# Per-position head attention and four-bit feed-forward tail, rebuilt with other operations and another order

## The diff under test

The attention no longer rotates: queries and keys belong to the same position, so the rotation cancels in their product. Channels lie on the partitions. TensorE makes the keys from weight columns shifted by one head at a time, VectorE multiplies them with the queries straight from PSUM, and TensorE sums the eight channels of each sub-head with a matrix of ones. These products are plain float32, no longer split in high and low parts. GpSimd leaves the attention except for two small operations. The four-bit grid is made from a square that ScalarE computes and two VectorE passes; ScalarE centres x for the first quantizer, VectorE reads the up projection from PSUM. Most tiles exist once for each row, the order of all engines is new, and function tables of ScalarE are loaded by small calls of their own. The grid of the weights, made at 20 to 60 us, uses the same quantizer. The five weight blocks of this attention leave the tensor that is split in high and low parts, and the rotation table is no longer loaded.

```diff
+    def dve_absmax(self, dve, src):
+        dve.tensor_reduce(self.am[:, :], src, AX.X, ALU.max, apply_absolute_value=True).then_inc(self.step, 1)
     def dve_scale(self, dve, k, src):
-        if k:
-            self.wait_out(dve, k - 1)
-        dve.tensor_reduce(self.am[:, :], src, AX.X, ALU.max, apply_absolute_value=True).then_inc(self.step, 1)
+        self.dve_absmax(dve, src)
         dve.wait_ge(self.step, self.at(k, 1))
+        dve.tensor_scalar(self.st[:, :], self.am[:, :], TIE_UP / 6.0, 1e-12, ALU.mult, ALU.max)
         dve.tensor_scalar(self.sc[:, :], self.am[:, :], 1.0 / 6.0, 1e-12, ALU.mult, ALU.max).then_inc(self.step, 1)
         dve.wait_ge(self.step, self.at(k, 2))
-        dve.reciprocal(self.rs[:, :], self.sc[:, :]).then_inc(self.step, 1)
+        dve.reciprocal(self.rs[:, :], self.st[:, :]).then_inc(self.step, 1)
...
-    def dve_power(self, dve, k):
-        self.wait_divided(dve, k)
-        if k:
-            self.wait_out(dve, k - 1)
-        dve.tensor_scalar(self.power[:, :, :].bitcast(I32), self.v[:, :, :].bitcast(I32), EXPONENT, None,
-                          ALU.bitwise_and).then_inc(self.step, 1)
-        dve.wait_ge(self.step, self.grid_at(k, 1))
-        dve.tensor_scalar(self.round[:, :, :], self.power[:, :, :], 1.0, TO_HALVES, ALU.max, ALU.mult)\
-            .then_inc(self.step, 1)
...
+    def act_square(self, act, k):
+        act.wait_ge(self.step, self.at(k, 4 + self.f))
+        act.activation(self.sq[:, :, :], self.v[:, :, :], ACT.Square, scale=math.sqrt(self.STEP))\
+            .then_inc(self.squared, 1)
+    def dve_round(self, dve, k, sign=ALU.subtract):
+        dve.wait_ge(self.squared, k + 1)
+        dve.scalar_tensor_tensor(self.sum[:, :, :], self.sq[:, :, :], self.BASE, self.v[:, :, :],
+                                 ALU.add, sign).then_inc(self.step, 1)
+        dve.wait_ge(self.step, self.at(k, 5 + self.f))
+        dve.scalar_tensor_tensor(self.v[:, :, :], self.sq[:, :, :], self.BASE, self.sum[:, :, :],
+                                 ALU.add, ALU.subtract).then_inc(self.step, 1)
...
+    def dve_x_divide(self, dve, c):
+        r, k, n = c % 2, c // 2, P // BLK
+        q = self.QX[r]
+        dve.wait_ge(self.xc_done, c + 1)
+        q.dve_absmax(dve, self.blocks(self.xc[r]))
+        dve.wait_ge(self.rstd_done, c + 1)
+        dve.wait_ge(q.step, q.at(k, 1))
+        for j in range(CT):
+            ins = dve.tensor_scalar(q.sc[:, j * n:(j + 1) * n], q.am[:, j * n:(j + 1) * n],
+                                    self.r6[:, r, j:j + 1], 1e-12, ALU.mult, ALU.max)
+        ins.then_inc(q.step, 1)
+        dve.wait_ge(q.step, q.at(k, 2))
+        dve.reciprocal(q.st[:, :], q.sc[:, :]).then_inc(q.step, 1)
+        dve.wait_ge(q.step, q.at(k, 3))
+        dve.scalar_tensor_tensor(q.rs[:, :].rearrange("p (t b) -> p t b", t=CT),
+                                 q.st[:, :].rearrange("p (t b) -> p t b", t=CT), 6.0 * TIE_DOWN,
+                                 self.r6[:, r, :].unsqueeze(2).to_broadcast([P, CT, n]), ALU.mult, ALU.mult)\
+            .then_inc(q.step, 1)
+        q.divide(dve, k, self.blocks(self.xc[r]))
...
+    def dve_x_round(self, dve, c):
+        r, k = c % 2, c // 2
+        wait(dve, self.x_turned, c - 1 if c >= 2 else 0)
+        self.QX[r].dve_round(dve, k, ALU.add)
+        self.QX[r].out(dve, k, self.QX[r].sum[:, :, :])
...
+    def act_silu(self, act, c, j):
+        act.wait_ge(self.gu_ready, CT * c + j + 1)
+        wait(act, self.h_done, CT * (c - 2) + j + 1 if c >= 2 else 0)
+        act.activation(self.SG[c % 2][:, j, :], self.g_banks[j][:, 0:INTER], ACT.Silu).then_inc(self.silu_done, 1)
+    def dve_h(self, dve, c):
+        r, k = c % 2, c // 2
+        for j in range(CT):
+            dve.wait_ge(self.silu_done, CT * c + j + 1)
+            dve.tensor_tensor(self.H[r][:, j, :], self.SG[r][:, j, :], self.u_banks[j][:, 0:INTER], ALU.mult)\
+                .then_inc(self.h_done, 1)
+        dve.wait_ge(self.h_done, CT * (c + 1))
+        self.QH[r].dve_scale(dve, k, self.blocks(self.H[r]))
+        self.QH[r].divide(dve, k, self.blocks(self.H[r]))
+    def act_h_square(self, act, c):
+        self.QH[c % 2].act_square(act, c // 2)
+    def dve_h_round(self, dve, c):
+        wait(dve, self.h_turned, 2 * (c - 1) if c >= 2 else 0)
+        self.QH[c % 2].dve_round(dve, c // 2)
...
+    def pe_turn_h(self, pe, c, made):
+        r = c % 2
+        self.QH[r].wait_out(pe, c // 2)
+        pe.wait_ge(self.silu_done, CT * made)
+        wait(pe, self.ht_done, 2 * c)
+        for n, (bank, a) in enumerate(self.h_at):
             for j in range(CT):
-                ins = pe.transpose(self.h_banks[n][0:KT[n], j * P:(j + 1) * P],
-                                   self.HQ[:, j, n * P:n * P + KT[n]], self.env.ident)
-            ins.then_inc(self.h_turned, 1)
+                ins = pe.transpose(bank[0:KT[n], a + j * P:a + (j + 1) * P],
+                                   self.HQ[r][:, j, n * P:n * P + KT[n]], self.env.ident)
+            if n:
+                ins.then_inc(self.h_turned, 1)
 
...
+    def pe_query(self, pe, c):
+        pe.wait_ge(self.xt_done, c + 1)
+        pe.matmul(self.m_banks[c][:, CN:], self.env.wdiff[:, 0:P], self.XT[:, c, :], start=True, stop=True)\
+            .then_inc(self.q_ready, 1)
+    def act_query(self, act, c):
+        act.wait_ge(self.q_ready, c + 1)
+        act.activation(self.Q[:, c, :], self.m_banks[c][:, CN:], ACT.Copy, scale=float(1.0 / SD ** 0.25)).then_inc(self.q_done, 1)
+    def pe_keys(self, pe, c, n):
+        u = HEADS // 2 * c + n
+        wait(pe, self.multiplied, u - 1)
+        bank = self.k_banks[n % 2]
+        for i in range(2):
+            a = P + (2 * n + i) * HD
+            ins = pe.matmul(bank[:, i * CN:(i + 1) * CN], self.env.wdiff[:, a:a + P], self.XT[:, c, :], start=True, stop=True)
+        ins.then_inc(self.k_ready, 1)
+    def dve_multiply(self, dve, c, n):
+        u = HEADS // 2 * c + n
+        if n == 0:
+            dve.wait_ge(self.q_done, c + 1)
+        dve.wait_ge(self.k_ready, u + 1)
+        wait(dve, self.scored, HEADS // 2 * (c - 1) + n + 1 if c else 0)
+        dve.tensor_tensor(self.PD[:, 2 * n:2 * n + 2, :], self.k_banks[n % 2][:, :].rearrange("p (i n) -> p i n", i=2),
+                          self.Q[:, c, :].unsqueeze(1).to_broadcast([P, 2, CN]), ALU.mult).then_inc(self.multiplied, 1)
+    def pe_score(self, pe, c, n):
+        pe.wait_ge(self.multiplied, HEADS // 2 * c + n + 1)
+        if n == 0:
+            pe.wait_ge(self.v_done, c + 1)
+        sc = self.m_banks[c][:, 0:CN].rearrange("p (t s g) -> p t s g", t=CT, s=HEADS)
+        for s in (2 * n, 2 * n + 1):
+            for t in range(CT):
+                ins = pe.matmul(sc[:, t, s, :], self.PD[:, s, t * P:(t + 1) * P], self.env.sub_sum[:, :],
+                                start=True, stop=True)
+        ins.then_inc(self.scored, 1)
...
-            dve.tensor_tensor(self.RC[:, t, :], self.q_banks[t][:, 0:2 * P], self.env.rope1[:, t, 0, :], ALU.mult)
-            dve.tensor_tensor(self.RS[:, t, :], self.q_banks[t][:, 2 * P:], self.env.rope1[:, t, 1, :], ALU.mult)\
-                .then_inc(self.cos_done, 1)
...
-    def pool_rope(self, pool, c):
-        pool.wait_ge(self.cos_done, CT * (c + 1))
-        wait(pool, self.multiplied, c)
-        wait(pool, self.pool_multiplied, c)
-        pool.tensor_tensor(self.QK[:, :, :], self.RC[:, :, :], self.RS[:, :, :], ALU.add).then_inc(self.roped, 1)
...
-    def pool_multiply(self, pool, c):
-        pool.wait_ge(self.roped, c + 1)
-        wait(pool, self.soft, 5 * (c - 1) + 2 if c else 0)
-        self.multiply(pool, c, 1).then_inc(self.pool_multiplied, 1)
...
-    def dve_scores(self, dve, c, t):
-        dve.wait_ge((self.multiplied, self.pool_multiplied)[t], c + 1)
-        sc = self.SC[:, :, :].rearrange("p a m -> p (a m)")
-        dve.tensor_reduce(sc[:, t * P:(t + 1) * P], self.PD[:, t * P:(t + 1) * P, :], AX.X, ALU.add)\
-            .then_inc(self.soft, 1)
...
+    def dve_values(self, dve, c, t):
+        if t == 0:
+            dve.wait_ge(self.v_done, c + 1)
+            dve.wait_ge(self.weighed, 2 * c + 2)
+        v = self.V2[:, c, t, :, :]
+        v = bass.AP(v.tensor, v.offset, [v.ap[0], (HD, HEADS), (1, HD), (HD, HEADS)])
+        dve.tensor_tensor(
+            self.PV[:, t, :, :].rearrange("p (n e) s -> p n e s", n=HEADS),
+            self.W[:, t * HEADS:(t + 1) * HEADS, :].unsqueeze(2).to_broadcast([P, HEADS, HD, HEADS]), v, ALU.mult)\
+            .then_inc(self.pv_done, 1)
...
+    def act_table(self, act, func):
+        act.wait_ge(self.load.filled, 1)
+        act.activation(self.env.spare[:, :], self.env.rms_eps[:, :], func)
...
+        fp4.pe_gate_up(pe, 0, 0, 0)
+        pe.wait_ge(moe.added, 4)
+        fp4.pe_gate_up(pe, 0, 1, 0)
+        self.pe_keep(pe, 1, 8)
         fp4.pe_turn_x(pe, 1)
         self.pe_keep(pe, 1, 2)
+        fp4.pe_gate_up(pe, 1, 0, 0)
+        fp4.pe_gate_up(pe, 1, 1, 0)
```

(182 more changed lines are left out.)

627 lines of the change are left out of this document (218 added, 409 removed).

## The computation

```python
q, k = _rotary(x @ Wq), _rotary(x @ Wk)        # same position: 16 sub-heads of 8 channels
...
scores = jnp.einsum('bsnd,bsmd->bsnm', q, k) / HEAD_DIM ** 0.25
aw = jax.nn.softmax(scores, axis=-1)           # over the 8 heads
...
a = attn1 - lam * attn2
rms = jax.lax.rsqrt(jnp.mean(a * a, axis=-1, keepdims=True) + EPS)
...
scale = jnp.maximum(jnp.max(jnp.abs(xb), axis=-1, keepdims=True) / 6.0, 1e-12)   # blocks of 16
idx = jnp.searchsorted(_MID, jnp.abs(xb / scale))
q = _GRID[idx] * jnp.sign(xb / scale) * scale  # grid 0, .5, 1, 1.5, 2, 3, 4, 6
```

## Where the time went without the edit

| | before |
|---|---|
| time, median of 2 runs | 296.81 us (293.44 to 300.18) |
| profiled execution | 293.7 us |
| span of the slowest core in it | 291.9 us |
| cores in it | 286.2 to 291.9 us |
| VectorE busy over the span | 221.0 us (76%), 507 instructions |
| TensorE busy | 233.9 us (80%), 1290 instructions |
| ScalarE busy | 124.0 us (42%) |
| GpSimd busy | 112.5 us (39%) |

### Profiler output for the unedited kernel

One profiled execution on the slowest core, in us unless ns is written; L12 is line 12 of the kernel. 1 busy time (PEld: TensorE's weight loads), 2 busy tenths in 40 slices (PEclk: granted clock), 3 DMA queues, 4 the chain that ended last, 5 costly groups with the idle time before them and its releaser, 6 DMA issues.

```text
span 291.9 us, 3968 instructions; the slowest of 8 cores (286.2 to 291.9 us)
## 1 busy us (share of the span) xinstructions
PE 233.9 (80%) x1290; PEld 176.8 (61%) x1290; DVE 221.0 (76%) x507; ACT 124.0 (42%) x275; POOL 112.5 (39%) x116
## 2 busy tenths in 40 slices
PE   0238599879999987999999899977998891197893
PEld 0135487768888986888788778853356540153353
DVE  2588999999854437464759837897996899998992
ACT  1466486557553013224478757744312210314311
POOL 1395947587653026101725424550003652300000
PEclk9999879999986557657599959999999798579999
DMA  6999100000000000000000000000000000000001
GB/s 137 309 341 317 42 3 0 0 2 2 2 0 1 2 0 0 0 3 0 0 2 0 1 1 2 0 0 2 0 0 1 2 0 0 0 0 1 2 1 36
DMA packets 3677, 8.88 MB, mean 30 GB/s; under 512 B 366, under 2 KB 1947, under 8 KB 3528
## 3 DMA queue, kind: packets, MB, share of 16 engines
q1 hardware_dynamic: 3656, 8.62, 9.5%
HBM read 8.36 MB, written 0.26 MB: 30 GB/s over the span
## 4 chain that ended last, share of the span: by engine, by line
PE 41%; DVE 33%; issue 10%; POOL 6%; ACT 4%; DMA 4%; SPq 1%; POOLq 0%; DVEq 0%; ACTq 0%
PE bank L91 10%; PE bank L92 7%; PE bank L93 7%; DMA load_fc<-in_fc1T 4%; PE bank L743 4%; DVE moe_act L564 3%; PE bank L526 3%; DVE diff_value_products L1325 2%; PE bank L766 2%; PE bank L765 2%; PE bank L764 2%; POOL moe_act_lo L581 2%; DVE moe_gated L556 1%; DVE diff_a L1347 1%; DVE fp_h_v L924 1%
## 5 line engine op out<-in xcount | busy, mean ns | idle before, releaser
L581 POOL TENSOR_TENSOR moe_act_lo<-moe_act,moe_act_hi 128x256 fp32r<-128x256 f32 x68 | 53.9, 804 | 63.4 <-ACT moe_act_hi L575 63.4
L91 PE MATMUL bank<-moe_xh,fc1h 128*128 128x256 f32 x136 | 47.5, 349 | 1.8 <-DVE moe_gated L556 1.7
L564 DVE SCALAR_TENSOR_TENSOR moe_act<-moe_gated,small,moe_weights 128x256 f32<-128x256 f32 x60 | 42.3, 704 | 2.8 <-ACT moe_weights L537 2.8
L92 PE MATMUL bank<-moe_xh,fc1l 128*128 128x256 f32 x136 | 43.2, 318 | 0.0
L93 PE MATMUL bank<-moe_xl,fc1h 128*128 128x256 f32 x136 | 43.0, 317 | 0.0
L543 ACT ACTIVATE moe_gelu<-bank,small 128x256 f32<-128x256 f32 x68 | 31.8, 471 | 22.8 <-PE bank L93 22.2
L1437 PE MATMUL bank<-identb 128*128 128x512 bf16 x161 | 39.7, 390 | 0.0
L556 DVE SCALAR_TENSOR_TENSOR moe_gated<-bank,small,moe_gelu 128x256 f32<-128x256 f32 x60 | 28.4, 475 | 14.4 <-ACT moe_gelu L543 14.3
L91 PEld LDWEIGHTS bank<-moe_xh,fc1h 128*128 128x128 f32 x136 | 30.7, 226 | 8.1 <-issue 3.5
L575 ACT ACTIVATE moe_act_hi<-moe_act 128x256 fp32r<-128x256 f32 x68 | 26.7, 412 | 12.3 <-DVE moe_act L564 10.5
L92 PEld LDWEIGHTS bank<-moe_xh,fc1l 128*128 128x128 f32 x136 | 31.1, 228 | 0.0
(11 more groups left out here) (240 smaller groups left out, 475.7 us busy)
## 6 DMA issues: line engine op xcount, KB each, us to landing
load_fc<-in_fc1T SPq DMA_DIRECT2D x3, 640.0 KB, 10.9
ret_decay<-in_decay SPq DMA_DIRECT2D x1, 1536.0 KB, 16.7
load_attn<-in_attnW SPq DMA_DIRECT2D x1, 960.0 KB, 14.2
load_fc<-in_fc2T SPq DMA_DIRECT2D x3, 256.0 KB, 10.9
ret_rope<-in_rope SPq DMA_DIRECT2D x1, 512.0 KB, 14.8
rope<-in_rope SPq DMA_DIRECT2D x1, 512.0 KB, 19.4
fp4w_gate_up<-in_wgu SPq DMA_DIRECT2D x1, 384.0 KB, 18.3
load_fc<-in_fc2T SPq DMA_DIRECT2D x1, 320.0 KB, 12.5
```

The costliest lines, as they stand in the source:

```text
L91: pe.matmul(out, w_hi, x_hi, start=start, stop=False)
L92: pe.matmul(out, w_lo, x_hi, start=False, stop=False)
L564: dve.scalar_tensor_tensor(self.A[:, g % self.ACTS, :], self.T[:, e % 3, :], self.env.mult[:, e:e + 1], self.WS[:, pair % 2, e % 2 * CN:(e ...
L581: pool.tensor_tensor(self.AL[:, g % self.RING, :], self.A[:, g % self.ACTS, :], self.AH[:, g % self.RING, :].bitcast(F32), ALU.subtract).t ...
```

## Expected

VectorE was taken to bound the last 100 us: about 24 us less work against 19 to 20 us of waits gains 4 to 5 us, plus 1 to 2 us earlier. From 293.4 us that makes 287 us, range 280 to 294.

## Measured

New time over old: 1.0215, so slower.

| | before | after |
|---|---|---|
| time, median | 297.98 us (293.44 to 303.17, 10 runs) | 301.56 us (300.35 to 303.48, 11 runs) |
| ratio after to before | | 1.0215 (95% interval 1.0157 to 1.0274) |
| span of the slowest core | 291.9 us | 299.1 us |
| VectorE busy | 221.0 us | 199.3 us |
| TensorE busy | 233.9 us | 247.1 us |

What follows compares the result with a forecast made beforehand.

Steps and rivals of the forecast that it cites:

- VectorE's work shrinks by about 24 us: Last 100 us: about 8 us less VectorE work in four quantizer calls and 16 us less in two attention rows.
- the product of 1.22 us "alone": Attention before: VectorE products said to take 1.22 us alone, but 3.38 and 3.62 us while GpSimd ran beside them.
- About 19 to 20 us come back as waits: Last 100 us: new handovers between engines, table loads, gate projections and the end make VectorE wait 19 to 20 us.
- the same 3.3 us at the end: VectorE's wait behind the last down projection, 3.27 us before, expected to stay and counted among the forecast waits.
- The walk through the new order: Estimated waits: 2.5 us at attention's start, 5 between its units, 2 to 3 per table load or gate projection, 3.3 at end.
- 4 to 5 us gained in the tail, 1 to 2 us before it: Last 100 us gain 4 to 5 us; smaller weight split and shorter weight grid give 1 to 2 us earlier.
- The way to be slower: Both feed-forwards: TensorE idles before gate projections, clock falls to 0.53, its work doubles, 301 us; slower overall had 0.09.

## Looking back

### Why the prediction was wrong

Layer 1 below is the stretch from VectorE's first feed-forward statistics to its last addition, median of the eight cores: 99.2 us before, 107.6 us after.

**The main cause is TensorE's clock in the new feed-forward.** The new order left TensorE without work for 3.3, 4.4 and 5.0 us ahead of the turns of x for rows 1, 2 and 3. Behind these gaps the granted clock was 0.70, 0.61 and 0.54 over the gate and up projections, and these took 3.6, 4.2 and 4.7 us where they had taken 2.86 us at full clock. VectorE waited for their results. With nothing changed but 56 more idle multiplications in the three gaps, the projections took 2.6 us each, VectorE's waits for the SiLU fell from 12.0 to 6.4 us on the same core, layer 1 fell from 107.6 to 100.6 us, and the kernel from 1.0215 to 0.9982 of the time before. The 6.4 us that stay were measured at a granted clock of 1.00 in these three projections, so the gaps do not account for them. Before the change VectorE never waited for the SiLU; that the new order of the feed-forward sets the rest is likely, and no run isolates it. The Trainium skill, page "TensorE: Matmul & The Clock Gate", section "Why this matters for your kernels", advises against idle gaps between bursts of matmuls, since the clock then drops to its lower level; the trace agrees, with 0.54 behind the gap of 5.0 us.

**The second cause is the opposite fault in the same queue.** Ahead of the turns of h and of the attention's first output, idle multiplications (10, 20, 10 and 18) were still in the queue when the data was ready: VectorE had finished row 2's h at 278.8 us, and its turn came at 286.1 us, behind the projection and ten idle multiplications of 2.3 us. Shortening them alone took 4.2 us off layer 1. With both, layer 1 took 97.5 us and the kernel 0.9841 of the time before.

**"VectorE's work shrinks by about 24 us": right in kind, too large.** In layer 1 it shrank from 87.3 to 70.3 us, by 17 us: by some 7 us in the feed-forward, where 8 were forecast, and by 11 us in the attention, where 16 were. Two prices failed. The value products were put at 1.2 us and took 1.88 us, four of them, and the products from PSUM at 0.6 us and took 0.69 us, eight of them: 3.4 us in all. The groups of the kernel after (count, busy, mean ns, idle):

```profile
L1360 DVE TENSOR_TENSOR diff_value_products<-diff_weights,diff_v_twice 128x1024 f32<-128x1024 f32 x4 | 7.5, 1885 | 0.1
L1293 DVE TENSOR_TENSOR diff_products<-bank,diff_q 128x512 f32<-128x512 f32 x8 | 5.4, 686 | 4.0 <-PE bank L1284 4.0
```

The price of the value product stood in the trace before: the second one of VectorE began at 253.92 us, when GpSimd's had ended (250.94 us and 2.77 us long), and still took 1.89 us. So the 3.62 us of the first one was only half due to GpSimd. Nor was the product of 1.22 us "alone": it began 0.04 us ahead of GpSimd's product, and it was GpSimd's that then took 3.40 us. The product of 3.38 us began 0.12 us behind GpSimd's next one and ended 1.1 us behind its end.

```profile
226.80 3.40 POOL L1265 TENSOR_TENSOR diff_products<-diff_qk 128x1024 f32<-128x1024 f32 x1
...
234.21 2.42 POOL L1265 TENSOR_TENSOR diff_products<-diff_qk 128x1024 f32<-128x1024 f32 x1
...
253.92 1.89 DVE L1325 TENSOR_TENSOR diff_value_products<-diff_weights,diff_v 128x1024 f32<-128x1024 f32 x1
```

**"About 19 to 20 us come back as waits": this is the step that failed most.** All of VectorE's waits in layer 1 came to 33.8 us, 25 us more than the 8.4 us before. The forecast sum counts the wait that was there already ("the same 3.3 us at the end"), so it stands for all waits and not for the added ones, and it was taken from the work saved without giving back the 8.4 us of before; that slip made the forecast gain smaller, and the waits were still some 14 us too few. The walk through the new order gave several handovers in about the right place and size: 2.7 us for the attention's first product, 1.9 us for the scores, 3.9 us at the end, 2.0 us for the first output. But it took all of TensorE's durations at full clock and looked at idle multiplications as filling only. The two largest waits were 11.3 us for the SiLU and 8.2 us for the down projection (before: none and 4.0 us). The longer blocks ahead of the turns of x took 5.6 us off the first and nothing off the second; the shorter blocks ahead of the turns of h took 2.6 us off the second. With both, all waits of one core fell from 35.1 to 25.2 us. So about 10 us of them were TensorE's clock and queue, and even without these they would have been 5 to 6 us above the forecast.

**"4 to 5 us gained in the tail, 1 to 2 us before it": the first did not come, the second is not shown.** Layer 1 became 8.4 us longer. It began at 186.7 us and not earlier than before (186.6 us). From core to core this start differs by 6 to 7 us, so a gain of 1 to 2 us from the smaller weight split and the shorter weight grid is not shown, and not excluded either.

**The way to be slower was named and was given too small a chance.** The prediction described TensorE idling ahead of the gate projections, the clock falling as after the idle stretch of the kernel before, and 301 us; the time was 301.56 us. It had 0.09 for slower by over 2%. That the two numbers nearly agree is in part luck: it let projections, idle multiplications and turns take twice as long, while the projections took 1.3 to 1.6 times the 2.86 us of before, and some 4 us came from idle blocks that were too long and 7 us from work that did not shrink. The diff gives the size of the blocks: 8, 20 and 16 idle multiplications of 0.22 us each cover 1.8, 4.4 and 3.5 us. The stretches that they stand in, from the end of TensorE's work before to the turn of x, then took 5.0, 8.7 and 8.5 us. A walk through the new order gives an estimate of these stretches beforehand, and the prediction did not set the one against the other.

**The attention was not the culprit.** With the new attention alone in the kernel before, layer 1 took 95.4 us, 3.8 us less than 99.2, and the kernel 0.9847 of the time before. Its new waits for the keys and the scores came to 6.3 and 2.7 us, and it gained all the same. The rest of the change, the new feed-forward with its idle multiplications, then cost 12.2 us, of which the two edits of idle multiplications return 10.1 us. For the other 2 us there is a place in the trace and no run: the last addition of the mixture of experts comes 9.07 us after the start of layer 1 in the kernel after and 7.05 us before. In the new order VectorE divides row 0's x ahead of the gate of the last expert. That gate so comes 4.9 us after the start of layer 1 and not 2.1 us, and TensorE waits 2.06 us for what it feeds:

```profile
195.62 0.48 DVE L557 SCALAR_TENSOR_TENSOR moe_act<-bank,small,moe_gelu 128x256 f32<-128x256 f32 x1
...
197.41 0.58 PE L88 MATMUL bank<-moe_act_hi,fc2h 128*128 128x256 f32 x1 [2.06 <-POOL moe_act_lo L582]
```

In this wait and behind it the granted clock was 0.50, and row 0's projection took 3.3 us on this core (3.1 to 4.2 us over the eight) against twice 1.45 us before. No run moved that gate or filled this gap; row 0's projection stayed at 3.1 to 4.3 us in every kernel with the new feed-forward.

### What to carry to other kernels

Where idle multiplications hold TensorE's clock, they are part of the schedule: each change of another engine's order moves the gaps, and each block has to be counted again against the work that it spans. Too short, and the next real multiplications run at half clock for the most part; too long, and it waits in the queue; here the two cost 7.0 and 4.2 us. Work taken off the bounding engine is only worth what remains after its new waits, so add up the waits with durations at the clock that the new gaps will leave.

### What the runs showed of the hardware

- A gap of 3.3 us in TensorE's work was enough here to find the next projection partly at half clock (0.70 granted), while the gap of 1.2 us ahead of row 1's turn in the kernel before left it at 1.00. During the gaps of 3.3 and 4.4 us themselves the view still showed 1.00: the fall came behind them.
- Adding 56 multiplications that nobody reads, 56 times 0.22 us, or 12 us of TensorE's time, made the kernel 2.3% faster (1.0215 to 0.9982).
- A product of 128x1024 float32 elements on VectorE took 1.22 us with one pattern of operands, started 0.04 us ahead of GpSimd's, and 1.88 to 1.90 us with another; both read broadcast operands from SBUF. What in the pattern sets it was not tried.
- Where products of VectorE and GpSimd met, the one that began second was the one that grew: GpSimd's to 3.40 us beside VectorE's of 1.22 us, and VectorE's to 3.38 and 3.62 us, ending 1.1 and 1.7 us behind the end of GpSimd's.
